# Expert weights read as rows of 2 KB, and a fourth raw buffer for them

**Profiler page.** The page is one execution under the profiler, slowest core; times in us unless marked ns, Lnnn a source line. Parts: engine busy times, 40 slices in busy tenths (PEclk is TensorE's granted clock), DMA queues, the critical chain, the costliest instruction groups (busy, mean ns, idle before and its releaser), DMA issues. The chain is left out here.

```text
span 1037.4 us, 14514 instructions
## 1 busy us (share of the span) xinstructions
PE 914.7 (88%) x4377; PEld 741.6 (71%) x4377; DVE 767.0 (74%) x1817; ACT 502.9 (48%) x867; POOL 496.6 (48%) x424
## 2 busy tenths in 40 slices
PE   5399999999999999999869999999849989696980
PEld 3277888888888888888658888888637667474860
DVE  5778788888888898888667767777666877584740
ACT  4345555555554555545552222222236867573750
POOL 3356566666765666667500000000036566765652
PEclk9799999999999999999989999999959999897995
DMA  8001111111111111111844654441129999898843
GB/s 291 1 25 37 57 46 57 41 56 47 57 36 57 46 56 42 56 37 49 297 135 143 254 206 143 144 141 66 63 77 312 324 291 287 225 275 224 247 63 40
DMA packets 52759, 131.03 MB, mean 126 GB/s; under 512 B 12156, under 2 KB 14588, under 8 KB 46528
## 3 DMA queue, kind: packets, MB, share of 16 engines
q1 hardware_dynamic: 41248, 114.67, 31.5%
q0 software_dynamic: 11424, 15.29, 8.1%
HBM read 106.53 MB, written 35.91 MB: 137 GB/s over the span
## 5 line engine op out<-in xcount | busy, mean ns | idle before, releaser
L584 POOL TENSOR_TENSOR a_t<-a_t 128x512 f32<-128x512 f32 x80 | 104.1, 1302 | 107.6 <-DVE a_t L367 107.6
L220 PE MATMUL a_PQ<-w_h,a_xT_h 128*128 128x512 f32 x384 | 109.3, 407 | 21.8 <-DVE w_l L354 21.8
L1056 DVE TENSOR_TENSOR w_l<-raw,w_h 128x1024 fp32r<-128x1024 f32 x96 | 114.7, 1222 | 14.6 <-ACT w_h L1049 13.0
L593 POOL TENSOR_TENSOR a_fQ<-a_fQ,a_den 128x512 f32<-128x512 f32 x64 | 86.9, 1358 | 62.9 <-DVE a_den L405 62.9
L763 PE MATMUL r_PY<-w_h,r_o_h 128*128 128x512 f32 x256 | 107.1, 418 | 9.1 <-DVE r_o_l L854 9.1
L1026 POOL TENSOR_SCALAR r_vr<-r_mv 128x1 f32<-128x1 f32 x16 | 8.4, 524 | 211.4 <-DVE r_mv L865 211.4
L220 PE MATMUL a_PQ<-w_l,a_xT_h 128*128 128x512 f32 x384 | 105.9, 399 | 0.0
L220 PE MATMUL a_PQ<-w_h,a_xT_l 128*128 128x512 f32 x384 | 103.4, 391 | 0.0
L1154 POOL DMA_INDIRECT out<-m_y,si x38 | 64.9, 1707 | 80.5 <-DMA out<-m_y,si 52.5
L763 PE MATMUL r_PY<-w_l,r_o_h 128*128 128x512 f32 x256 | 102.1, 399 | 0.0
L763 PE MATMUL r_PY<-w_h,r_o_l 128*128 128x512 f32 x256 | 102.1, 399 | 0.0
(11 more groups left out here) (169 smaller groups left out, 2190.3 us busy)
## 6 DMA issues: line engine op xcount, KB each, us to landing
raw<-in_wgu SPq DMA_DIRECT2D x32, 1024.0 KB
oT<-a_o SPq DMA_DIRECT2D x64, 256.0 KB, 2.4
raw<-in_wd SPq DMA_DIRECT2D x32, 512.0 KB
v_l<-oT SPq DMA_DIRECT2D x11, 1024.0 KB, 6.6
v_h<-oT SPq DMA_DIRECT2D x5, 1024.0 KB, 6.3
out<-r_x SPq DMA_DIRECT2D x18, 256.0 KB, 2.0
a_xin<-in_x SPq DMA_DIRECT2D x16, 256.0 KB, 2.9
v_l<-in_wq SPq DMA_DIRECT2D x4, 1024.0 KB, 12.5
```

The costliest lines, as they stand in the source:

```text
L220: last = eng.matmul(bank[:, :], a[:, k, :], w[:, 4 * i + k, :], start=s == 0 and k == 0, stop=s == 2 and k == 3)
L584: eng.tensor_tensor(t1[:, r % 2, :], t1[:, r % 2, :], t2[:, r % 2, :], ALU.add).then_inc(sm["xr"], 1)
L593: eng.tensor_tensor(q, q, den[:, n % 2, :].unsqueeze(2).broadcast_to([P, 4, P]), ALU.mult).then_inc(sm["fs"], 1)
L1056: eng.tensor_tensor(low, src, high.bitcast(F32), ALU.subtract).then_inc(sm["m_wl"], 1)
```

**Timings so far.**

- median of 3 runs: 1043.91 us (1041.49 to 1047.62)
- profiled execution: 1039.17 us, its span 1037.4 us
- TensorE, VectorE, ScalarE, GpSimd busy: 88%, 74%, 48%, 48%
- 1 MB load of `wo` in rows of 2 KB, issue to landing: 8.1 us
- 1 MB load of `oT` in rows of 8 KB, issue to landing: 6.6 us

**Computes.**

```python
x = x + attention(layernorm(x))                 # 16 heads, 4 KV heads, dim 128, causal linear
xf = layernorm(x)
scores = softmax(xf @ w_cls.T)                  # 64 columns: 32 experts, 32 "zero" experts
topk_idx = top_k(scores + bias, 8)
w = 1.5 * scores[topk_idx] / sum                # w_r: routed (index < 32), w_z: the rest
for e in range(32):                             # at most 256 tokens each
    g, u = split(buf[e] @ w_gate_up[e])         # w_gate_up[e]: 512 x 512
    y[e] = (silu(g) * u) @ w_down[e]            # w_down[e]: 256 x 512
x = x + sum_over_routed(w_r * y) * (1 + sum(w_z))
```

**Patch.** The host leaves the expert weights in their own layout, and the loads gather them with a row of 2 KB (512 values) as the contiguous piece: four such rows a partition for gate/up, two for down. A fourth raw buffer lies in `v_h` tiles 20 to 23 and `v_l` tiles 20 and 21; the weights of expert 3 go there during routing, the gate/up part at chunk 5 and the down part at chunk 14, once VectorE is done with the rows kept there. In the loop the load of expert e then waits for the split of expert e-4, where it waited for that of e-3.

```diff
--- before.py
+++ after.py
@@ -737,9 +737,13 @@
                     if c >= 1:
                         store_w(c - 1)
                     if 2 <= c < 5:
-                        e = c - 2
-                        eng.dma_start(raw[e][:, 0:4, :], wgu[e]).then_inc(sm[f"m_wg{e}"], 16)
-                        eng.dma_start(raw[e][:, 4:6, :], wd[e]).then_inc(sm[f"m_wd{e}"], 16)
+                        load_up(sm, eng, raw, wgu, c - 2)
+                        load_down(sm, eng, raw, wd, c - 2)
+                    if c == 5:
+                        load_up(sm, eng, raw, wgu, 3)
+                    if c == NC - 2:
+                        eng.wait_ge(sm["r_ol"], 4 * (NC - 2))
+                        load_down(sm, eng, raw, wd, 3)
                 for t in range(2):
                     eng.dma_start(out[T + t * P:T + (t + 1) * P, :], x2[:, 1, :]).then_inc(sm["r_so1"], 16)
                 store_w(NC - 1)
@@ -1033,18 +1037,25 @@
 
 def part_of(raw, w, e, part):
 
-
     if part < 2:
-        a, b = 2 * part, 4 * (e % 3) + 2 * part
+        src, i = raw[e % 4][0][:, 2 * part:2 * part + 2, :], 4 * (e % 3) + 2 * part
     else:
-        a, b = 4, 12 + 2 * (e % 4)
-    return (x[:, i:i + 2, :].rearrange("p k t -> p (k t)") for x, i in ((raw[e % 3], a), (w, b)))
+        src, i = raw[e % 4][1], 12 + 2 * (e % 4)
+    return src.rearrange("p k t -> p (k t)"), w[:, i:i + 2, :].rearrange("p k t -> p (k t)")
+
+
+def load_up(sm, eng, raw, wgu, e):
+    eng.dma_start(raw[e % 4][0], wgu[e].rearrange("(k p) f -> p k f", p=P)).then_inc(sm[f"m_wg{e % 4}"], 16)
+
+
+def load_down(sm, eng, raw, wd, e):
+    eng.dma_start(raw[e % 4][1], wd[e].rearrange("(k p) f -> p k f", p=P)).then_inc(sm[f"m_wd{e % 4}"], 16)
 
 
 def split_high(sm, eng, raw, w_h, e, part):
     if part != 1:
         kind = "m_wd" if part == 2 else "m_wg"
-        eng.wait_ge(sm[f"{kind}{e % 3}"], 16 * (e // 3 + 1))
+        eng.wait_ge(sm[f"{kind}{e % 4}"], 16 * (e // 4 + 1))
     src, high = part_of(raw, w_h, e, part)
     eng.activation(high, src, ACT.Copy).then_inc(sm["m_wh"], 1)
 
@@ -1112,11 +1123,11 @@
             def _(eng):
                 eng.dma_start(ident[:, :], consts[:, 0:128]).then_inc(sm["m_id"], 16)
                 eng.wait_ge(sm["m_g01"], 16)
-                for e in range(3, NE):
-                    eng.wait_ge(sm["m_wl"], 3 * (e - 3) + 2)
-                    eng.dma_start(raw[e % 3][:, 0:4, :], wgu[e]).then_inc(sm[f"m_wg{e % 3}"], 16)
-                    eng.wait_ge(sm["m_wl"], 3 * (e - 3) + 3)
-                    eng.dma_start(raw[e % 3][:, 4:6, :], wd[e]).then_inc(sm[f"m_wd{e % 3}"], 16)
+                for e in range(4, NE):
+                    eng.wait_ge(sm["m_wl"], 3 * (e - 4) + 2)
+                    load_up(sm, eng, raw, wgu, e)
+                    eng.wait_ge(sm["m_wl"], 3 * (e - 4) + 3)
+                    load_down(sm, eng, raw, wd, e)
 
             @block.gpsimd
             def _(eng):
@@ -1345,7 +1356,9 @@
         attention(nc, sm, x, wq, wk, wv, wo, tabs, ca, oT, w_h, w_l, v_h, v_l)
         gi = ctx.enter_context(nc.sbuf_tensor("gi", [P, 12], U32))
         si = ctx.enter_context(nc.sbuf_tensor("si", [P, 64], U32))
-        raw = [ctx.enter_context(nc.sbuf_tensor(f"raw{i}", [P, 6, 512], F32)) for i in range(3)]
+        raw = [(t[:, 0:4, :], t[:, 4:6, :]) for t in
+               [ctx.enter_context(nc.sbuf_tensor(f"raw{i}", [P, 6, 512], F32)) for i in range(3)]]
+        raw.append((v_h[:, 20:24, :], v_l[:, 20:22, :]))
         routing(nc, sm, x, wo, wc, bias, cr, oT, xn2d, out, gi, si, raw, wgu, wd, w_h, w_l, v_h, v_l)
         experts(nc, sm, wgu, wd, xn2d, out, gi, si, raw, cr, w_h, w_l)
 
@@ -1380,8 +1393,8 @@
         "wo": np.asarray(L0_attn_Wo).T,
         "wc": np.asarray(L0_ffn_w_cls).T,
         "bias": np.asarray(L0_ffn_bias),
-        "wgu": np.asarray(L0_ffn_w_gate_up).reshape(NE, 4, P, 512).transpose(0, 2, 1, 3),
-        "wd": np.asarray(L0_ffn_w_down).reshape(NE, 2, P, 512).transpose(0, 2, 1, 3),
+        "wgu": np.asarray(L0_ffn_w_gate_up),
+        "wd": np.asarray(L0_ffn_w_down),
         "tabs": tabs.astype(np.float32),
         "ca": ca.astype(np.float32),
         "cr": cr.astype(np.float32),
```

**Predicted.** GpSimd's chain of scatter waits sets the expert loop's pace; 1.2 us less over 22 waits gives about 27 us, bounded by TensorE's 23.6 us of gather waits, so 20 us off: 1024 us, range 1006 to 1043.

**Outcome.** New time over old: 0.9955, so close to no change.

| | before | after |
|---|---|---|
| median, timed side by side | 1043.62 us (19 runs) | 1038.4 us (19 runs, 1032.08 to 1044.96) |
| ratio | 1 | 0.9955, 95% interval 0.9933 to 0.9977 |
| profiled execution | 1039.17 us | 1043.49 us, its span 1041.7 us |

The change makes the kernel 0.45% faster, about 5 us.

What follows compares the result with a forecast made beforehand.

Steps and rivals of the forecast that it cites:

- 1.2 us less: Expert loop, scatter landing: 2 KB weight packets cut the queueing from 2.0 to 0.75 us, about 27 us over 22 waits.
- the pace of the expert loop: From about 770 us GpSimd sets it, losing 52.5 us to scatter waits; TensorE loses 23.6 us to late gathers.
- the 2.0 us: Scatter under load: 8 rows per engine, each queued behind one weight packet of 0.25 us, delay landing an estimated 2.0 us.
- The 8.0 us between two scatters: Expert loop: end of one scatter's issue to the next scatter takes 8.0 us while weights stream, 3.4 us in the tail.
- a us of landing at 22 us of kernel time: Expert loop: scatter landing saved counts once for each of 22 waits, so 1.2 us less gives about 27 us.
- its bound, the 23.6 us: Expert loop: TensorE's gather waits, 23.6 us, limit the gain, and not all of them go.
- The step that failed: Expert loop: every scatter row queues behind one weight packet, so 2 KB packets cut 2.0 us to 0.75, 1.2 us less.
- The fourth buffer: Moves 1.5 MB (4.3 us of DMA) into routing; no weight is waited for, so alone it brings little beside slack.
- The rival that didn't come: Loads come too late: an exposed third of 2.3 us in 28 experts adds 21 us, 1065 us less some gain; slower 0.12.

**Why the change brought 5 us and not 20.**

The 5 us come from the rows of 2 KB; the fourth buffer brought nothing. They are few because the scatters hardly land sooner: from the end of a scatter's issue to the end of its last row (its landing) it took 4.82 us before and 4.87 us after on average, and 4.38 us with the 2 KB rows alone, where the prediction counted on 1.2 us less.

**What the prediction had right.** It put the pace of the expert loop in GpSimd's scatters and TensorE's gathers, both held up by the streaming weights. With the loop's weight loads left out, the kernel took 997.22 us against 1041.42 us, the waits for scatters fell from 52.5 to 19.2 us and those of TensorE for gathers from 23.6 to 0.4 us. How the 44 us divide between scatters and gathers isn't shown.

**What came out by luck, and what was off beside the main step.** The prediction said that a scatter's landing loses about 2.0 us to the weights. Measured are 4.82 us under load and 2.68 us in the tail, with no loads about, so 2.1 us; but the sum behind the 2.0 us, eight rows that each wait for one weight packet, isn't how these 2.1 us come about (next paragraph); so the agreement is luck. The 8.0 us between two scatters that it read from the trace was one of the longest cases. It priced a us of landing at 22 us of kernel time, one for each wait. Leaving the loads out gave 44 us for 2.0 us of landing, which is the same price, but those 44 us hold the faster gathers and a higher clock of TensorE as well, so they don't confirm it. And its bound, the 23.6 us that TensorE waits for gathers, was too low: without the loads 44 us came off, part of it because TensorE's own work from 770 us on took 199.7 us in the place of 208.3, at the higher clock.

**The step that failed.** The prediction took every scatter row to queue behind exactly one weight packet, so that packets of 2 KB in the place of 5.4 KB would cut 2.0 us to 0.75 and the landing by 1.2 us. The landing became 0.4 us shorter at best, with the 2 KB rows alone. The step was wrong in two ways.

- Half of the 2.1 us lies before the scatter's first row. From the end of a scatter's issue to its first row it takes 0.57 us with no loads about and 1.58 us with them in the kernel before; it takes 1.70 us in the changed kernel and 1.47 us with 2 KB rows alone. In single cases 796 KB (of 1024 bytes) of weights went ahead of a first row before, and 1178 KB after. Smaller rows left this part as it was.
- Once the rows run, about two small weight packets pass where one large one did. While both queues are active, 6.0 KB of weights went by for each gather or scatter packet before (about one packet), and 4.3 KB after (about two packets): less by 28%, where the prediction counted on 63% (5.4 KB to 2). The gathers and scatters moved 81 KB/us before and 74 with the fourth buffer alone, against 93 and 91 in the two kernels with 2 KB rows and whole loads, and 88 to 90 in the three with loads in pieces. All kernels with large packets lie below all those with small ones, so this shift is clear, and it is small. For the scatters alone, from the first row's start to the last row's, 3.2 KB of weights went by for each row before (0.56 packets, not one) and 2.6 KB after (1.30 packets). The rows took 3.2 us from first to last both before and after, 2.9 us with the 2 KB rows alone, and 2.3 us with the loads left out: some 1.0 us was there to win, and 0.1 to 0.3 us of it came (each of these means has a standard error of about 0.2 us).

The Trainium skill, DMA: Bandwidth & Descriptors, section Queues, rings and completion order, says that a DMA engine goes round its queues and drains a whole packet of several descriptors from one before it switches. By that rule a scatter's row needn't wait for exactly one weight row. The trace agrees in so far as about one weight row went by for each scatter or gather packet before, and about two after; no run here shows how long a turn is.

**What the measured 0.45% is.** The whole change took 0.9955 of the time before. That gain is the 2 KB rows: with them alone and three buffers the kernel took 0.9959 of the time (95% interval 0.9929 to 0.9990), where the whole change gave 0.9955 (0.9933 to 0.9977) and the fourth buffer alone 1.0005. In the profile of the rows alone the landing is 4.38 us in the place of 4.82 and GpSimd waits 45.3 us for scatters in the place of 52.5. One execution each can't carry a difference of that size, and the profiled execution of the changed kernel, which was one of its longer ones, shows neither (4.87 and 51.7 us). So that the rows bring the 5 us is shown, and so is the gathers' and scatters' larger share of the DMA traffic; that this share becomes 5 us by way of the landing is argued.

**The fourth buffer.** The prediction said that a fourth buffer brings little, as no engine waits for a weight. That was right: alone it gave 1.0005 (0.9977 to 1.0033). The 1.5 MB that it moves out of the loop, an estimated 4.3 us of DMA time, can't be seen in the kernel's time.

**The rival that didn't come.** The prediction's strongest way to a slower kernel was loads that arrive too late. No engine waits for a load in the changed kernel, and 2 KB rows move 343 GB/s where the larger ones moved 355. Lateness is real once the loads are held back: with 512 KB in line at most, ScalarE waited 132.5 us for weights and the kernel took 1.0556 of the time.

**Open.** Why the first row of a scatter comes a microsecond later while weights stream. It isn't the size of a row (1.58 and 1.70 us), nor that of one load instruction: with the loads cut in pieces of 256 KB it still took 1.70 us, and up to 1164 KB went ahead. Nor is it the gathers that GpSimd issues on the same queue just before: in 20 of the 24 scatters of the kernel before no recorded gather packet started between the issue's end and the first row, and those 20 took 1.57 us on average. Holding the loads to at most 768 or 512 KB in line brought 1.32 and 1.21 us, but made the weights late and the traffic thinner as well, so the amount in line and the load on the engines aren't told apart.

**What to carry to other kernels.**

When small indirect transfers share the DMA engines with a bulk stream, split their delay into the part before the first row and the part while rows run, and price each, before crediting smaller bulk packets with a proportional gain. Leaving the bulk loads out in one run tells what the contention costs in all (here 44 us); cutting their packets to 2 KB won a tenth of it, and a deeper buffer nothing, as no wait for a weight was there to remove. Holding loads back shortens the small transfers, but once the stream is late it costs more than it gives (here 0.4% and 5.6%).

**What the runs showed of the hardware.**

- The bulk stream did nearly as well in small packets: over the time that they took, 2 KB packets ran at 343 GB/s beside gathers and scatters, packets of 5.4 KB on average at 355 GB/s.
- A transfer issued by GpSimd is stretched by loads that another engine issues: the first row of a scatter came on average 0.57 us after its issue without loads, and 1.5 to 1.7 us after it with loads that aren't held back.
- TensorE pays twice for gaps. From 880 to 960 us it was busy for 59.12 of 80 us with the loads, and its granted clock fell to 1.2 GHz at 894, 928 and 952 us, after gaps (0.89 on average); without the loads it was busy for 77.58 us at 1.00 (2.4 GHz) throughout.
